# One attention stage of a four-layer kernel: values folded into the output weights, queries made turned, split passes, one pipeline

## The edit

`big_attention` goes and `normed_attention` stands in its place. At its start it multiplies value and output weights of each head (NHI, NLO) and splits Wq and Wk into high and low fp32r parts. Queries are made with features on partitions, in three fp32r passes; they are squared by ScalarE, summed over partitions by four f32 matmuls with a moving operand of one column, and their reciprocal root is the scale of four exponentials of 128 columns each, where one of 512 stood. Keys are made in three fp32r passes, normalised and turned as before. The attention weights multiply the context itself in one f32 pass, and the projection has three fp32r passes. All stages run in one pipeline over the turns. The output weights are loaded in the norm block before, the weights of the next feed-forward part inside the attention. The diff, cut to its core:

```diff
-    [("wq", KD * 2048), ("wk", 2048), ("wv", 2048), ("gq", 1), ("gk", 1)],
+    [("wq", KD * 2048), ("wk", 2048), ("wvT", 2048), ("gq", 1), ("gk", 1)],
...
-        def big_attention(s, tg, kind):
...
+        def normed_attention(s, tg):
...
+            UNITS = 8
+            OFF = dict(x_high=-6, x_low=-5, ctx_high=-4, ctx_low=-3, queries=0, squares=0, keys=0, key_squares=0, key_sums=0,
+                       key_rstd=0, query_sums=1, query_var=1, query_rstd=1, scale_keys=1, turn_keys=2, keys_out=2, scores=3,
+                       subtract=3, exponent=3, sums=4, normalise=4, turn_probs=4, probs_out=4, values=5, high=5, low=5,
+                       project_out=6, add=14)
...
+                    pe.wait_ge(wo_loaded[1].sem, 16)
+                    for n in range(UNITS):
+                        for j in range(2):
+                            h = 2 * n + j
+                            ins = pe.matmul(PS[n][:, j * DIM:(j + 1) * DIM], wvT[:, h * P:(h + 1) * P], WO[:, h, :], start=True, stop=True)
+                        ins.then_inc(v_ps.sem, 1)
...
+                    def queries(i, u, r):
+                        if u == 0:
+                            pe.wait_ge(x_lo.sem, x_lo.at(i, 1))
+                        earlier(pe, sq_done, i, u, 1)
+                        for j in range(2):
+                            h = 2 * u + j
+                            dst = PS[5][:, j * WT:(j + 1) * WT]
+                            passes = [(m[:, k * 2048 + h * P:k * 2048 + (h + 1) * P], x[:, r, k, :])
+                                      for k in range(KD) for m, x in ((WQH, XHI), (WQH, XLO), (WQL, XHI))]
+                            for n, (m, x) in enumerate(passes):
+                                ins = pe.matmul(dst, m, x, start=(n == 0), stop=(n == len(passes) - 1))
+                        ins.then_inc(q_ps.sem, 1)
+                    def query_sums(i, u, r):
+                        pe.wait_ge(sq_done.sem, sq_done.at(i, u + 1))
+                        earlier(pe, rstd_in, i, u, 1)
+                        for n in range(4):
+                            j, b = divmod(n, 2)
+                            at = 4 * (u % 2) + n
+                            ins = pe.matmul(PS[1][:, at:at + 1], SQQ[:, u % 2, j * WT + b * TOK:j * WT + (b + 1) * TOK], ONES[:, 0:1],
+                                            start=True, stop=True)
+                        ins.then_inc(q_sums.sem, 1)
...
+                    def keys(i, t, r):
+                        part, b = divmod(t, 2)
+                        if t == 0:
+                            pe.wait_ge(ctx_lo.sem, ctx_lo.at(i, 1))
+                        earlier(pe, k_scaled, i, t, 2)
+                        for n, (c, m) in enumerate(((CTH, WKH), (CTH, WKL), (CTL, WKH))):
+                            ins = pe.matmul(PS[6 + t % 2][:, :], c[:, r, b, :], part_of(m, part), start=(n == 0), stop=(n == 2))
+                        ins.then_inc(k_ps.sem, 1)
...
+                    def turn_keys(i, t, r):
+                        pe.wait_ge(k_scaled.sem, k_scaled.at(i, t + 1))
+                        earlier(pe, pT_sb, i, t, 3)
+                        for c in range(4):
+                            ins = pe.transpose(PS[2][:, c * P:(c + 1) * P], KN[:, t % 2, c * P:(c + 1) * P], IDENT[:, :])
+                        ins.then_inc(kT_ps.sem, 1)
...
+                    def scores(i, t, r):
+                        part, b = divmod(t, 2)
+                        if b == 0:
+                            pe.wait_ge(qT_sb.sem, qT_sb.at(i, 2 * part + 2))
+                        pe.wait_ge(kT_sb.sem, kT_sb.at(i, t + 1))
+                        earlier(pe, s_sub, i, t, 1)
+                        for c in range(4):
+                            ins = pe.matmul(PS[0][:, c * P:(c + 1) * P], QT[:, part % 2, c, b * TOK:(b + 1) * TOK],
+                                            KT[:, t % 4, c * P:(c + 1) * P], start=True, stop=True)
+                        ins.then_inc(s_ps.sem, 1)
...
+                    def turn_probs(i, t, r):
+                        pe.wait_ge(p_norm.sem, p_norm.at(i, t + 1))
+                        ahead = t + OFF["turn_probs"] - OFF["turn_keys"]
+                        if not isinstance(i, int) or i * STEP + ahead < turns * STEP:
+                            pe.wait_ge(kT_sb.sem, kT_sb.at(i, ahead + 1))
...
+                    def values(i, t, r):
+                        pe.wait_ge(pT_sb.sem, pT_sb.at(i, t + 1))
+                        if t == 0:
+                            pe.wait_ge(raw_loaded[0].sem, raw_loaded[0].at(i, 16))
+                        earlier(pe, av_sb, i, t, 1)
+                        pe.matmul(PS[3][:, :], CR[:, r, t % 2, :], PTS[:, t % 2, :], start=True, stop=True).then_inc(av_ps.sem, 1)
...
+                    def project_out(i, t, r):
+                        part, b = divmod(t, 2)
+                        pe.wait_ge(av_sb.sem, av_sb.at(i, t + 1))
+                        if t == 0 and not (isinstance(i, int) and i == 0):
+                            pe.wait_ge(x_done.sem, x_done.at(i - 1, 1))
+                        dst = PS[4][:, b * DIM:(b + 1) * DIM]
...
+                            cols = slice(c * P, (c + 1) * P)
+                            for n, (u, m) in enumerate(((UHI, NHI), (UHI, NLO), (ULO, NHI))):
+                                ins = pe.matmul(dst, u[:, t % 2, cols], m[:, 4 * part + c, :], start=(t == c == n == 0),
+                                                stop=(t >= STEP - 2 and c == 3 and n == 2), skip_group_check=True)
                         ins.then_inc(out_ps.sem, 1)
...
+                    run(pe, dict(scores=(scores, STEP), turn_keys=(turn_keys, STEP), values=(values, STEP), queries=(queries, STEP),
+                                 keys=(keys, STEP), turn_probs=(turn_probs, STEP), query_sums=(query_sums, STEP),
+                                 project_out=(project_out, STEP)))
...
+                    def query_var(i, u, r):
+                        dve.wait_ge(q_sums.sem, q_sums.at(i, u + 1))
+                        if not (isinstance(i, int) and i == 0):
+                            dve.wait_ge(rstd_out.sem, rstd_out.at(i - 1, u + 1))
+                        at = 4 * (u % 2)
+                        dve.tensor_scalar(qvar[:, u, :], PS[1][:, at:at + 4], P * 1e-5, None, ALU.add).then_inc(rstd_in.sem, 1)
+                    def key_sums(i, t, r):
+                        dve.wait_ge(k_sq.sem, k_sq.at(i, t + 1))
+                        chain[0].link(dve.tensor_reduce(ksum[:, t % 2, :], SQK[:, t % 2, :].rearrange("p (h c) -> p h c", h=4), AX, ALU.add))
+                        earlier(dve, k_rstd, i, t, 2)
+                        dve.tensor_scalar(kvar[:, t % 2, :], ksum[:, t % 2, :], 1.0 / P, 1e-5, ALU.mult, ALU.add).then_inc(k_var.sem, 1)
...
+                    def scale_keys(i, t, r):
+                        dve.wait_ge(k_rstd.sem, k_rstd.at(i, t + 1))
+                        earlier(dve, kT_ps, i, t, 2)
+                        dve.tensor_tensor(KN[:, t % 2, :].rearrange("p (h c) -> p h c", h=4),
+                                          PS[6 + t % 2][:, :].rearrange("p (h c) -> p h c", h=4),
+                                          krstd[:, t % 2, :].unsqueeze(2).broadcast_to([P, 4, P]), ALU.mult).then_inc(k_scaled.sem, 1)
...
+                    def subtract(i, t, r):
...
                         dve.wait_ge(s_ps.sem, s_ps.at(i, t + 1))
...
+                        chain[0].link(dve.tensor_reduce(nmax[:, t % 2, :], S, AX, ALU.max, negate=True))
+                        earlier(dve, pT_ps, i, t, 2)
                         dve.tensor_tensor(PR[:, t % 2, :].rearrange("p (h c) -> p h c", h=4), S,
                                           nmax[:, t % 2, :].unsqueeze(2).broadcast_to([P, 4, P]), ALU.add).then_inc(s_sub.sem, 1)
...
+                    def low(i, t, r):
+                        dve.wait_ge(oT_sb.sem, oT_sb.at(i, t + 1))
+                        earlier(dve, out_ps, i, t, 2)
+                        dve.tensor_tensor(ULO[:, t % 2, :], PS[3][:, :], UHI[:, t % 2, :].bitcast(F32),
+                                          ALU.subtract).then_inc(av_sb.sem, 1)
...
+                    run(dve, dict(add=(add, 1), sums=(sums, STEP), subtract=(subtract, STEP), low=(low, STEP), scale_keys=(scale_keys, STEP),
+                                  query_var=(query_var, STEP), key_sums=(key_sums, STEP)), start_of_period, end_of_period)
...
+                    def queries(i, u, r):
+                        part, half = divmod(u, 2)
+                        act.wait_ge(q_ps.sem, q_ps.at(i, u + 1))
+                        if part >= 2:
+                            act.wait_ge(s_ps.sem, s_ps.at(i, 2 * (part - 2) + 2))
+                        elif not (isinstance(i, int) and i == 0):
+                            act.wait_ge(s_ps.sem, s_ps.at(i - 1, 2 * (part + 2) + 2))
+                        act.activation(QT[:, part % 2, 2 * half:2 * half + 2, :].rearrange("p h t -> p (h t)"), PS[5][:, :],
```

(205 more changed lines are left out.)

211 lines of the change are left out of this document (66 added, 145 removed).

## The program it belongs to

```python
# shapes of the weights: Wq (256, 2048), Wk (128, 2048), Wv (128, 2048), Wo (2048, 256)
def rmsnorm(x, g, eps=1e-5):
    var = jnp.mean(jnp.square(x), axis=-1, keepdims=True)
    return x * jax.lax.rsqrt(var + eps) * g
# per head: q = rmsnorm(x Wq, gq), k = rmsnorm(ctx Wk, gk), v = ctx Wv
# softmax(q k^T / sqrt(128)) v, heads side by side, times Wo;
# x <- x + tanh(gate) * that  (x read through a layer norm before)
```

## Where the time went without the edit

| what | before |
|---|---|
| time, median of 3 runs (lowest to highest) | 2910.68 us (2909.98 to 2936.62) |
| the profiled execution: its time, its span | 2907.97 us, 2906.2 us |
| busy: PE, VectorE, ScalarE, GpSimd | 2450.2, 1614.9, 1095.6, 643.3 us |
| share of the span: the same | 84%, 56%, 38%, 22% |
| TensorE's mean granted clock | 0.916 of full |

### Its profile

How to read it: one execution, slowest core, us unless ns; L and a number is a source line. 1 busy time by engine, 2 the same in 40 slices (tenths; PEclk the granted TensorE clock), 3 DMA queues, 4 the chain that set the end, 5 groups by cost and what they waited for, 6 DMA issues and landing times. The chain is left out here.

```text
span 2906.2 us, 46437 instructions
## 1 busy us (share of the span) xinstructions
PE 2450.2 (84%) x15998; PEld 1876.4 (65%) x15999; DVE 1614.9 (56%) x3750; ACT 1095.6 (38%) x1906; POOL 643.3 (22%) x558
## 2 busy tenths in 40 slices
PE   4999735799994999896999999996957987889998
PEld 3666423699993666685666666665845765766667
DVE  5666376666667444565555555554665665432227
ACT  2555322444441444322555555552213554212211
POOL 2000000222221000211333333332224441430014
PEclk7999566899997999998999999998977999799999
DMA  2000120200001000001000000000000000331112
GB/s 77 6 5 4 44 70 0 98 8 8 8 1 58 1 1 1 6 1 75 2 2 2 2 2 2 2 0 31 1 3 5 6 4 30 145 121 45 46 38 82
DMA packets 34960, 75.60 MB, mean 26 GB/s; under 512 B 8625, under 2 KB 28721, under 8 KB 31618
## 3 DMA queue, kind: packets, MB, share of 16 engines
q1 hardware_dynamic: 31746, 65.31, 6.2%
q0 software_dynamic: 3072, 8.39, 0.9%
HBM read 57.17 MB, written 16.52 MB: 25 GB/s over the span
## 5 line engine op out<-in xcount | busy, mean ns | idle before, releaser
L942 DVE TENSOR_REDUCE nmax<-PS 128x4 f32<-128x512 f32 (+1 forms) x320 | 168.9, 578 | 171.6 <-PE PS L690 165.5
L1468 POOL TENSOR_TENSOR STAT<-STAT,MHALF 128x4 f32<-128x4 f32 x128 | 128.8, 1007 | 273.5 <-DVE STAT L1642 272.7
L1054 ACT ACTIVATE pT<-PS 128x512 f32<-128x512 f32 x256 | 149.7, 600 | 101.8 <-PE PS L713 101.0
L1641 DVE TENSOR_REDUCE STAT<-QT 128x4 f32<-128x512 f32 x128 | 87.4, 683 | 128.3 <-ACT QT L1703 128.3
L374 PE MATMUL PS<-IDENT,xn 128*128 128x128 f32 x224 | 38.6, 354 | 130.8 <-DVE xn L321 71.5
L2551 PE MATMUL PS<-EXP_routed,XT_routed 128*128 x312 | 142.1, 599 | 2.3 <-DVE XT_routed L2628 2.3
L734 PE MATMUL PS<-pT,vs 128*32 128x128 f32 (+1 forms) x2048 | 130.8, 300 | 0.4 <-ACT avT L1064 0.4
L1523 PE MATMUL PS<-WREG,XS 128*128 128x512 f32 x256 | 123.5, 605 | 8.8 <-DVE QT L1650 8.8
L1951 ACT ACTIVATE H<-PS 128x512 f32<-128x512 f32 x64 | 38.2, 598 | 230.2 <-PE PS L1882 230.2
L563 POOL TENSOR_TENSOR hrstd<-hvar,MHALF 128x16 f32<-128x16 f32 x32 | 92.9, 2905 | 142.3 <-DVE hvar L906 142.3
L374 PEld LDWEIGHTS PS<-IDENT,xn 128*128 128x128 f32 x224 | 37.0, 191 | 132.7 <-DVE xn L321 72.4
(11 more groups left out here) (367 smaller groups left out, 6910.2 us busy)
## 6 DMA issues: line engine op xcount, KB each, us to landing
EXP_routed<-experts SPq DMA_DIRECT2D x8, 1536.0 KB, 11.7
WREG<-weights SPq DMA_DIRECT2D x4, 1536.0 KB, 8.9
rows_in<-ZERO SPq DMA_DIRECT2D x1, 4992.0 KB, 16.2
XG_routed<-rows_in SPq DMA_DIRECT2D x39, 128.0 KB, 2.1
rows_out<-Y_routed SPq DMA_DIRECT2D x39, 128.0 KB, 1.7
WREG<-weights SPq DMA_DIRECT2D x2, 2129.0 KB, 11.2
WREG<-weights SPq DMA_DIRECT2D x2, 2048.5 KB, 9.4
WREG<-weights SPq DMA_DIRECT2D x2, 1089.0 KB, 6.8
```

What stands on the lines that cost most here:

```text
L942: ins = dve.tensor_reduce(dst, S[:, :, lo:hi], AX, ALU.max, negate=True)
L1054: act.activation(pT[:, u % PB, :], PS[2 + u % 2][:, :], ACT.Exp, scale=float(HD) ** -0.5).then_inc(p_exp.sem, 1)
L1468: pool.tensor_tensor(qrstd[:, m % 2, :], qvar[:, m % 2, :], MHALF[:, 0:4], ALU.pow).then_inc(rstd_out.sem, 1)
L1641: ch.link(dve.tensor_reduce(qsum[:, m % 2, :], SQ[:, m % 2, :].rearrange("p (h c) -> p h c", h=4), AX, ALU.add))
```

## On the chip

The edit saved 4.4% of the run time.

The kernel took 2792.99 us (median; 2772.2 to 2810.61) against 2918.59 us for the kernel before (median of four runs, three of them those of the table above): a ratio of 0.956, 95% interval 0.947 to 0.965, about 126 us less. That is within the predicted range, 7 us under the predicted 2800. So what follows compares the attention stage alone, from its first load to the next block's first load.

What follows compares the result with a forecast made beforehand. TensorE was taken to bound the attention stage: 7.2 us a step, 7.5 with the ScalarE and VectorE loop, 480 us for 64, plus 20 makes 500, 111 less than before. Forecast 2800 us, range 2765 to 2850.

Steps and rivals of the forecast that it cites:

- TensorE bounds the stage, before and after: In the attention stage, TensorE sets the time: busy 549 of 611 us before, and the main limit of the new stage.
- 7.2 us of TensorE work a step: In each attention step: 3.1 us of f32 columns, 3.6 us of fp32r columns and 0.5 us of weight loads for query sums.
- the 2048 f32 columns of a step: Turned keys, scores, turned weights and values in a step, at about 1.52 ns a column: 3.1 us.
- The query sums: Four one-column matmuls a step still load full weights: eight loads, 1.05 us if none overlapped, taken as 0.5 us.
- The fp32r term: 7680 fp32r columns in each attention step, at about 0.47 ns a column: 3.6 us.
- 0.3 us a step added for the loop through ScalarE and VectorE: In the attention step, a second, close limit of about 7 us with handoffs; both limits together were put at 7.5 us.
- The exponentials: Four a step in the loop through ScalarE and VectorE, about 1.1 us, guessed from 0.63 for one of 512.
- ScalarE's passes over 512 columns: In the loop through ScalarE and VectorE; the two squares, for example, were taken at 0.60 us each.
- 20 us for set-up and filling: Added once to the attention stage, from the folded stage's 366 us on eight turns of 43.2 us.
- The way to slower: Attention loop with one PSUM bank per use not hidden: 10 us a step, stage 660 us, kernel about 2960; slower: 0.04.

## Review

### Why the prediction was right, and where its terms were off

**The cause.** The attention stage got shorter by 133 us, from 611 to 478 us, because TensorE, which sets its pace, has less to do in each of the 64 steps and is no longer left idle at the ends of the turns. That TensorE sets the pace is shown: one more f32 pass of 512 columns a step, 0.86 us by the trace, made the stage longer by 53.7 us, where 55 us were expected if it adds in full. The shares, as far as runs and the trace price them: three fp32r passes in place of one f32 pass, 46 us (measured by putting the f32 pass back); the pipeline that runs on over the turns, 42 us (measured by emptying it at each turn); the value projection that folding leaves out, 54 us (priced by the extra pass, not by undoing the folding of the value weights into the output weights); the turning of the queries left out, 0.43 us a step by the trace for an equal turning of the keys, 27 us; against them the four one-column sums that the queries' norm now needs, 0.89 us a step, 57 us. That makes 112 of the 133 us. The other 21 us are not settled. Some of them are likely idle time: TensorE idled 62 us in the kernel before, but only 37 us in the changed kernel with its pipeline emptied.

**TensorE bounds the stage, before and after: right for the kernel after.** There it is busy through all 56.64 us of a turn. Before it was busy 549 of 611 us; in the rest it waited, for VectorE, GpSimd and a load.

**7.2 us of TensorE work a step: right in sum (7.08 us), by luck, as two errors nearly cancel.** The prediction took 1.52 ns for every f32 column, a mean over the matmuls and turnings of before, and so 3.1 us for the 2048 f32 columns of a step. Matmuls cost 1.7 ns a column (0.86 us for 512), turnings 0.84 ns (0.43 us for 512). With two of the four f32 blocks turnings, the 3.1 us came out as 2.6 us. The query sums, guessed at half the price of their eight weight loads, 0.5 us, cost 0.89 us, 0.11 us from the start of one load to the next: the block of four f32 matmuls of 128 columns takes just as long for its eight loads, so hardly anything of the loads was hidden. The fp32r term, 7680 columns for 3.6 us, was right at 3.56 us. The Trainium skill's page "TensorE: Matmul & The Clock Gate", section "LDWEIGHTS (loading the stationary operand)", has a load take its columns over 1.2 GHz, an estimate of 107 ns for 128; the 0.89 us for eight loads, 0.11 us each, agree. The Trainium skill's page "FP8 and Floating Point Precision", section "TensorE Precision Notes", has true FP32 as four passes through the array. Here an f32 pass of 512 columns took 0.86 us and an fp32r pass 0.23 us, a ratio of 3.7, which comes near it.

**0.3 us a step added for the loop through ScalarE and VectorE: wrong.** This is the step that failed. The prediction put that loop at 7 us with its handoffs and let it push the step from 7.2 to 7.5 us. With two thirds of the query and projection passes left out, TensorE has room and the step falls to 6.1 us: that is the loop, with GpSimd's part of the softmax in it. It lies under TensorE's work, and the step of the changed kernel, 7.08 us, is TensorE's work alone, so nothing was to be added. The exponentials were guessed well enough (four at 0.32 us, 1.28 us, for a guess of 1.1). ScalarE's passes over 512 columns were taken at their full 0.6 us, but two of them start 0.47 us apart in the trace (1500.69 and 1501.16), so that part of the loop was counted too long.

**20 us for set-up and filling, taken from the folded stage of the other layer: 25 us** (478.1 less eight turns of 56.64). So the stage was forecast at 500 us and took 478; the gain was forecast as 111 us and measured as 133 us in the stage and 126 us on the whole kernel.

**The way to slower**, a loop through the other engines of 10 us a step, didn't come; the loop is at 6.1 us.

### What to carry to other kernels

Where one engine is busy without a gap, price each kind of its instructions by the distance between starts in a full stretch, not by a mean over kinds: here four f32 matmuls of 128 columns took 0.89 us, four turnings of the same shape 0.43 us, and four matmuls of a single column 0.89 us again. Before a chain through other engines is added to such a step, ask if it is longer than the busy engine's work; a run with some of that work left out shows where the chain begins to bind. Splitting f32 into three fp32r passes gave only a sixth of the cost of those matmuls back (46 of some 280 us, an estimate from 1.7 ns a column). The passes left out were worth more by the trace's prices (54 and 27 us, less 57 us for the new sums), and letting the pipeline run on about as much (42 us).

### What the runs showed of the hardware that was not expected

A sum over partitions by a matmul with one moving column is not nearly free: four of them cost 0.89 us a step, as much as a block of scores. The trace shows eight loads of 128 columns for either block, two for each f32 matmul, and one starts every 0.11 us in both.

The first attention stage, the same code in all six kernels, did not take the same time. The load that marks its end was issued at 340.0 us in one profile and at 374.7 us in another, with 348 to 363 us in the rest. The stretch from 100 to 200 us, in the kernel before and then in the kernel after:

```profile
100.00:200.00 100.00, 92.44 (x1042) 66.23 (x1044) 68.39 (x205) 57.06 (x108) 6.38 (x12) 1.00 0.02 5
```

```profile
100.00:200.00 100.00, 94.75 (x841) 66.49 (x843) 54.80 (x163) 45.79 (x88) 5.32 (x10) 0.76 0.02 5
```

TensorE was busy 92 and 95 of 100 us, but the granted clock was full (2.4 GHz) in the one and a mean of 0.76 in the other. The mean hides a fall. In steps of 10 us the kernel after shows:

```profile
100.00:110.00 10.00, 8.88 (x87) 6.18 (x86) 5.75 (x16) 5.39 (x11) 1.06 (x2) 0.85 0.01 2
110.00:120.00 10.00, 10.00 (x67) 6.98 (x66) 5.26 (x17) 3.13 (x6) 0.00 (x0) 0.50 0.02 7
...
160.00:170.00 10.00, 9.67 (x109) 6.94 (x108) 7.04 (x23) 5.49 (x11) 0.00 (x0) 1.00 0.03 8
```

The clock was full from 96 to 106 us, fell to 0.50 (1.2 GHz) after TensorE had been busy 8.9 of 10 us, stayed there from 110 to 150 us with TensorE busy 9.3 to 10 us of every 10, and was full again from 160 us. Of the other four profiles two had a mean of 1.00 in this stretch and two of 0.88. In the stretch from 31 to 100 us before it, the kernels before and after both had a clock of 0.65 with TensorE busy 56 of 69 us. What makes the clock fall in the one run and not in the other, in the same code, was not found. The end of this stage moves by 35 us over the six profiles, over a quarter of this change's gain, and that is enough for single times to spread by over 1%; where the clock fell in the runs without a profile is not on record.
